# A four-block transformer step on one core: queries and keys of the first attention projected once and spread over partitions by DMAs, both halves of the null keys in one product

### What does this kernel compute?

```python
x = x + attn_a(layernorm(x))     # 16 heads of 8, window of 128 keys and every 64th key
x = x + ffn(layernorm(x))
x = x + attn_b(layernorm(x))     # 16 heads of 64, causal, 2 null keys, distance bias
x = x + ffn(layernorm(x))

# attn_a
qkv = (x @ Wqkv).reshape(b, s, 3, 16, 8)
q, k, v = qkv[:, :, 0], qkv[:, :, 1], qkv[:, :, 2]
att = softmax(where(mask, einsum('bshd,bthd->bhst', q, k) / sqrt(8), -inf))
y = einsum('bhst,bthd->bshd', att, v).reshape(b, s, d) @ Wproj

# attn_b, the part with the null keys
k = concatenate([null_k, k], axis=2);  v = concatenate([null_v, v], axis=2)
q, k = l2norm(q) * q_scale, l2norm(k) * k_scale
sim = einsum('bhid,bhjd->bhij', q, k) * 8 + bias
```

### Which lines change?

Keys and queries of the first attention are each projected once, with weights of 128 plain columns. ACT writes the high half, DVE the low half, both into a buffer `hl`. SyncE's queue stores `hl` to a buffer in DRAM (one DMA for the keys, one for the queries) and reads it back with three DMAs each, which put the rows of each group and half where the 96-row layout wants them. Projections that take part in it fall from 8 to 2 per sequence. For the null keys, high and low half of the key stand side by side in one operand `nkx`, so that two matmuls replace three; the two column groups of the result are added when DVE takes them out of PSUM. Matmuls of the first attention that went over 128 rows in the peaks now go over 96. The strings of letters and the offsets of all streams are replaced.

```diff
 LAG = {
-    "SP": {"F": 10, "P": 108, "Z": 116, "S": 80, "V": 32},
+    "SP": {"F": 261, "P": 108, "Z": 232, "S": 80, "V": 32},
     "POOL": {"F": 125, "P": 108, "Z": 116, "S": 80, "V": 32},
-    "PE": {"F": 96, "P": 85, "Z": 120, "S": 81, "V": 32},
-    "ACT": {"F": 94, "P": 84, "Z": 120, "S": 80, "V": 32},
-    "DVE": {"F": 113, "P": 98, "Z": 127, "S": 80, "V": 32},
+    "PE": {"F": 44, "P": 58, "Z": 106, "S": 81, "V": 32},
+    "ACT": {"F": 9, "P": 54, "Z": 101, "S": 62, "V": 32},
+    "DVE": {"F": 41, "P": 57, "Z": 105, "S": 80, "V": 32},
 }
...
+        kept = nc.dram_tensor("kept", [2, P, 2, S], F16).ap()
...
+                    def stack(dst, kind, parts, stacked):
+                        for r, part in enumerate(parts):
+                            sp.dma_start(dst[r * 32:(r + 1) * 32, :, :],
+                                         kept[kind].rearrange("(g p) k s -> p g k s", g=GR)[:, :, part, :]).then_inc(stacked, 16)
                     def front(n):
+                        if n == 8:
+                            sp.wait_ge(a_lo, at(a_lo, 1))
...
+                            sp.dma_start(kept[0], hl[:, 0:2, :]).then_inc(a_kept, 16)
+                        if n == 9:
+                            sp.wait_ge(a_lo, at(a_lo, 2))
...
+                            sp.dma_start(kept[1], hl[:, 2:4, :]).then_inc(a_qkept, 16)
+                        if n == 10:
+                            sp.wait_ge(a_kept, at(a_kept, 16))
+                            stack(ka4, 0, (0, 0, 1), a_stacked)
+                        if n == 11:
+                            sp.wait_ge(a_qkept, at(a_qkept, 16))
+                            stack(qa4, 1, (0, 1, 0), a_qstack)
...
-                            pool.wait_ge(a_stacked, at(a_stacked, g + 1))
+                            pool.wait_ge(a_stacked, at(a_stacked, STACKS))
...
                         if u == 0:
                             pe.wait_ge(va_ready, at(va_ready, 1))
+                            pe.wait_ge(a_qstack, at(a_qstack, STACKS))
...
-                        if 6 <= n < 14:
+                        if 6 <= n < 8:
                             a = n - 6
-                            kind, grp = 1 - a // 4, a % 4
                             pe.wait_ge(xl_ready, at(xl_ready, 1))
-                            if a > 1:
-                                pe.wait_ge(a_stacked, at(a_stacked, a - 1))
-                            product(PROJ_A[a % 2][:], wa4h[:, kind, grp, :], wa4l[:, kind, grp, :], xh_a[:], xl_a[:]
-                                    ).then_inc(a_proj, 1)
+                            product(PROJ_A[a][:], wa2h[:, 1 - a, :], wa2l[:, 1 - a, :], xh_a[:], xl_a[:]).then_inc(a_proj, 1)
...
-                                kk, kl_ = [x[:].rearrange("p (n h) -> p n h", n=NN)[:, :, 2 * b:2 * b + 2] for x in (nkh, nkl)]
-                                ins = product(oo, kqh[:, Q, b, s], kql[:, Q, b, s], kk, kl_, first=(i == 0 and b == 4 * hf))
+                                pe.matmul(oo[:, :, :, at_], kqh[:, Q, b, s], kk[:, :, :, of],
+                                          start=(i == 0 and b == 4 * hf), stop=False, skip_group_check=True)
+                                pe.matmul(o[:, :, at_], kql[:, Q, b, s], kk[:, 0, :, of], start=False, stop=False, skip_group_check=True)
...
-                        if 6 <= n < 14:
+                        if 6 <= n < 8:
                             a = n - 6
                             act.wait_ge(a_proj, at(a_proj, a + 1))
-                            if a > 1:
-                                act.wait_ge(a_stacked, at(a_stacked, a - 1))
-                            copy(ht[:, a % 2, :], PROJ_A[a % 2][:]).then_inc(a_hi, 1)
+                            copy(hl[:, 2 * a, :], PROJ_A[a][:]).then_inc(a_hi, 1)
...
-                            v.scalar_tensor_tensor(out=dst[:, grp, :], in0=ht[:, a % 2, :], scalar=lo_rows[:, 2 * kind:2 * kind + 1],
-                                                   in1=PROJ_A[a % 2][:], op0=ALU.mult, op1=ALU.add).then_inc(a_stacked, 1)
+                            v.tensor_tensor(hl[:, 2 * a + 1, :], PROJ_A[a][:], hl[:, 2 * a, :], ALU.subtract).then_inc(a_lo, 1)
...
-                        v.tensor_copy(tops[:, hf, :, :, 0:NN], Z0[:, 0:T * NN * HH].rearrange("p (i n h) -> p i h n", i=T, n=NN)
-                                      ).then_inc(b_null, 1)
+                        halves = Z0[:, 0:2 * T * NN * HH].rearrange("p (x n m) -> p m n x", x=2, n=NN)
+                        v.tensor_reduce(tops[:, hf, :, :, 0:NN].rearrange("p i h n -> p (i h) n"), halves, AX.X, ALU.add).then_inc(b_null, 1)
```

More of the change, by code:

```diff
@@ L57 @@
     "SP": (
-        "ZZZZZZZZZZZZZZZZZZZZZZZZZZZZZZZZZZZZZZZZZZZZZZZZZZZZZZZZZZFFFFFFFFFFFFFFFFFFFFFFFFFFFFFFFFFFFFFF"
+        "FZZZZZZZZZZZZZZZZZZZZZZZZZZZZZZZZZZZZZZZZZZZZZZZZZZZZZZZZZZFFFFFFFFFFFFFFFFFFFFFFFFFFFFFFFFFFFFF"
         "FFFFFFFFFFFFFFFFFFFFFFFFFFFFFFFFFFFFFFFFFFFFFFFFFFFFFFFFFFFFFFFFFFFFFFFFFFFFFFFFFFFFFFFFFFFFFFFF"
@@ L62 @@
     "POOL": (
-        "FFFFFFFFFFFFFFFFFFFFFFFFFFFFFFFFFFPPPPPPPPPPPPPPPPPPPPPPPPPPPPPPPFFFFFFFPPPFFFFFFPPPPPPPPPPPPPPP"
-        "PFFFFFFPPPPSSSSSSSSSSSSSSSSSSSSSSSSSSSSSSSSSSSSSSFFFFFFFFFFFFFFFFFFFFFFFFFFFFFFFFFFFFFFFFFFFFFFF"
-        "FFFFFFFFFFFFFFFFFFFFFFFFFFFFFFFFFFSSFFZZZZZZZZZZZZZZZZZZZZZZZZZZZZZZZZZZZZZZZZZZZZZZZZZZZZZZZZZZ"
+        "FFFFFFFFFFFFFFFFFFFFFFFFFFFFFFFFFFPPPPPPPPPPPPPPPPPPPPPPPPPPPPPPFFFFFFFPPFFFFFFFFFFFFPPPPPPPPPPP"
+        "PPPPPPPPPPPSSSSSSSSSSSSSSSSSSSSSSSSSSSSSSSSSSSSSSSSFFFFFFFFFFFFFFFFFFFFFFFFFFFFFFFFFFFFFFFFFFFFF"
@@ L66 @@
+        "FFFFFFFFFFFFFFFFFFFFFFFFFFFFFFFFFFFFFFZZZZZZZZZZZZZZZZZZZZZZZZZZZZZZZZZZZZZZZZZZZZZZZZZZZZZZZZZZ"
         "VVVVVVVVVVVVVVVV"),
     "PE": (
[L68 to L71, removed]
+        "FPFFFFZFFPFPZFPZZFSSFZZFFFZSSFZFFFFZFSSFFFZSSFZFFFZSSFFZSSVZSSFZSSFZFFSSVZSSFFFFVSSVFFFSSZZVSSVF"
@@ L72 @@
+        "FFZZVSSZVSSZZSSVFFFFFSSZVZSSFFFVSSFVSSVZZPPPPVFFFFFFFZZVZFZPPVPPZZPFFPZZPPPFPPZZZZZFPFPPFFPFPFFP"
+        "PZZZFPFFFPFFFPFFFPFFPFFFFPPFPFFPZZZFPFFFPFZZPFFFFFZPFFFPFFZFFFPFZFFFPFFFFZFPZFPFPZFPFPFFPFFZFFZF"
+        "FFPPPPFFFZFFPPFF"),
     "ACT": (
-        "PFPFFFZZPPFFPPFFFFPFFFFFFFFFPPPPPFFFFFFPFFFFFPPPPFPPFFFPPFFPPFFFFFFPPPFFFPPFFFZZZZZZZZZZZZZZZZPZ"
-        "PFFFSFFFSSFFFSSFFFSSFSFSSSFFSSFSSSFFFSSFFSFFZZZZZZZZZZZZZZSFFZSFFSFFSFFFSZSFSZSFFFSSFFFSSFFZZSFF"
-        "SSSZZFFFFSSFFFSPZZFFFSSZZFFPPPFFFFFFZZPPPPPZZPFFFFFFFFPPPFFPPFFZZZZZPPPPFFFFZZZPPPFFFFZZPFFFFFFP"
+        "SFFFSZZZZZZZZZZZZZZSSFFSZSSFFZSSZSSFFFFSSZZSSFFFSPSSZZSSFFSSFZZPPPZZPPZZPFFFFFFFFPZZPPPPPZZZZZPP"
@@ L76 @@
+        "ZZZPPPPFFFFFFFFPFFPPZZPFFPFFFFPPFFFFFFFFFFZZPFPPFFFPPFFFFFFPPFFFPPPFFFFFFPFFFFFFPFFFFFFPPPFFFPPF"
+        "FPPFFFFFFFFFFFFPPFFFPPFFFPPFFFPZZZZZZZZZZZZZZZZFFFPZPFFSFFSFSFFFSFFSFFSFFSFFSSSSFFSSFFFSSFSSFFFS"
         "VVVVVVVVVVVVVVVV"),
     "DVE": (
-        "ZPPFFPFFPFFPPPFFZZFFPPFFZZZPPFFPFFFFPFPZZPFFPPPFFFPFFFPFPFFZZZFFFPFFFZPPZFFFPPFFFZFFFFFFPPFZPPPZ"
-        "FFPZPPPZFFFPZFFFPPFZFFPPZPPFFFZZFFFZPPZZFFFZZZFFFFFFZFFFFZZVZZZFFFFFFZZZVZVZZVVFFFFFFFFFFFFFFFVF"
-        "FFFFVFFFVFFVFFFVFVFFPFFFVPFFVFPFFVPFFPVFFVFFFPPFPFPFPFFZZZZZZZZZZZZZZZZZSSSSSSSSSSSSSSSSSSSSSSSS"
+        "ZPZPPFFFFFFFZZZZZZZZZZFFFFFFZZVFFFFFFFFFFFFFFFZZFFFVFFZVFFFVVFFZZVVFFFFVFFVPFFFVVPVFFVPFVPPVVPPP"
@@ L81 @@
+        "PFFFFFFFFFPZZZZZZZZZZZZZZZZZZPPPZZFPPFPPFFFPPZZZFFPPFFPFFPFFPFFZZFFPFFPFFFFPFPPPFFPZZZFFFPFFFFZP"
+        "FFPFFFZFFFPZFFFPZFFFPFFFFFFZFPZFFPPPZPFFFPPPFFFZFPFFZFFFPPFFFPFFFZPFFFPZSSSSSSSSSSSSSSSSSSSSSSSS"
         "SSSSSSSSSSSSSSSS"),
@@ L190, in program @@
         wst_kv = kqh[:].rearrange("p k b s -> p (k b s)")[:, 0:4 * H * DB].bitcast(F32)
-        wa4 = scratch[:, 2048:3072].rearrange("p (k g c) -> p k g c", k=2, g=GR)
+        wa2 = scratch[:, 2048:2048 + 2 * D].rearrange("p (k c) -> p k c", k=2)
         wa_sb = scratch[:, 3072:3072 + 3 * D]
@@ L198, in program @@
         qa4 = half(front_space, 2 * S, 4 * S)
-        ht = half(front_space, 4 * S, 5 * S)
+        hl = half(front_space, 4 * S, 6 * S)
         prob_a = front_space[:, 4 * S:7 * S].rearrange("p (n s) -> p n s", s=S)
@@ L218, in program @@
         part_rows = sb("part_rows", [P, GR * REPS])
-        rep_rows = sb("rep_rows", [P, REPS])
         lift_rows = sb("lift_rows", [P, GR])
@@ L242, in program @@
         epsb = sb("epsb", [P, 4])
-        wa4h = sb("wa4h", [P, 2, GR, P], F16)
-        wa4l = sb("wa4l", [P, 2, GR, P], F16)
+        kept = nc.dram_tensor("kept", [2, P, 2, S], F16).ap()
+        wa2h = sb("wa2h", [P, 2, D], F16)
+        wa2l = sb("wa2l", [P, 2, D], F16)
         wavh = sb("wavh", [P, D], F16)
@@ L259, in program @@
         odd = sb("odd", [P, NN * H])
-        nkh = sb("nkh", [P, NN * H], F16)
-        nkl = sb("nkl", [P, NN * H], F16)
+        nkx = sb("nkx", [P, 2, NN * H], F16)
+        nkh, nkl = nkx[:, 0, :], nkx[:, 1, :]
         nv_sb = sb("nv_sb", [NROWS, 2, DB])
@@ L330, in program @@
         a_hi = sem("a_hi")
+        a_lo = sem("a_lo")
+        a_qstack = sem("a_qstack")
+        a_kept = sem("a_kept")
```

(54 more changed lines are left out.)

### What does the profiler show before the change?

The page is one execution under the profiler, slowest core; times in us unless marked ns, Lnnn a source line. Parts: engine busy times, 40 slices in busy tenths (PEclk is TensorE's granted clock), DMA queues, the critical chain, the costliest instruction groups (busy, mean ns, idle before and its releaser), DMA issues.

```text
span 2686.0 us, 84556 instructions
## 1 busy us (share of the span) xinstructions
PE 2507.0 (93%) x34932; PEld 1626.1 (61%) x34932; DVE 1964.2 (73%) x4280; ACT 1754.1 (65%) x2775; POOL 1471.4 (55%) x2448
## 2 busy tenths in 40 slices
PE   2769999999999999999999999999999999999977
PEld 0335757657575765757566575756657575665746
DVE  6358595977869587695958769596886959688572
ACT  1246757667675766768577676867767686776755
POOL 3024737556473755647375663746566374656455
PEclk9779999999999999999999999999999999999988
DMA  1000000000000000000000000000000000000000
GB/s 43 1 5 2 7 5 6 6 2 6 6 7 5 7 6 2 6 6 7 5 6 2 6 6 6 7 5 7 2 6 6 6 7 5 6 2 6 2 5 6
DMA packets 20567, 16.42 MB, mean 6 GB/s; under 512 B 1856, under 2 KB 19936, under 8 KB 20064
## 3 DMA queue, kind: packets, MB, share of 16 engines
q1 hardware_dynamic: 20192, 11.02, 1.4%
HBM read 6.82 MB, written 4.19 MB: 4 GB/s over the span
## 4 chain that ended last, share of the span: by engine, by line
PE 70%; DVE 14%; POOL 10%; ACT 3%; issue 2%; DVEq 0%
PE scores_b L1192 11%; POOL km L853 8%; PE out_a L1001 5%; PE scores_a L979 4%; PE peaks_a L943 4%; PE scores_a L982 3%; PE peaks_b L1258 3%; PE scores_b L542 3%; PE peaks_a L947 3%; PE peaks_b L1153 3%; PE scores_b L544 2%; PE scores_b L543 2%; DVE scratch L1619 2%; PE out_b L1224 2%; DVE tops L1638 2%
## 5 line engine op out<-in xcount | busy, mean ns | idle before, releaser
L899 POOL TENSOR_TENSOR pl<-scratch,ph 128x256 f16<-128x256 f32 x1280 | 818.6, 671 | 286.6 <-ACT ph L537 285.9
L853 POOL TENSOR_TENSOR km<-front_space,head_rows 96x256 f16<-96x256 f16 x512 | 302.5, 622 | 503.8 <-PE scores_a L982 378.4
L887 POOL TENSOR_TENSOR kql<-scratch,kqh 128x256 f16<-128x256 f32 x512 | 333.0, 684 | 394.2 <-ACT kqh L537 394.2
L1416 ACT ACTIVATE scratch<-scores_b 128x1024 f32<-128x1024 f32 x320 | 326.7, 1021 | 118.4 <-PE scores_b L1202 99.5
L1638 DVE TENSOR_REDUCE tops<-peaks_b 128x2 f32<-128x1024 f32 (+2 forms) x384 | 320.9, 864 | 77.5 <-PE peaks_b L1162 74.2
L1339 ACT ACTIVATE front_space<-scores_a 128x512 f32<-128x512 f32 x448 | 265.2, 592 | 162.9 <-PE scores_a L982 161.5
L1483 DVE TENSOR_REDUCE amin<-peaks_a 128x2 f32<-128x512 f32 (+1 forms) x448 | 307.0, 685 | 63.5 <-PE peaks_a L947 62.1
L537 ACT ACTIVATE ph<-scratch 128x1024 f16<-128x1024 f32 x320 | 338.0, 1056 | 17.2 <-PE out_b L1226 13.8
L1224 PE MATMUL out_b<-vbh,ph 128*128 128x65 f16 x2560 | 285.7, 194 | 0.0
L1226 PE MATMUL out_b<-vbh,pl 128*128 128x65 f16 x2560 | 285.1, 194 | 0.0
L1225 PE MATMUL out_b<-vbl,ph 128*128 128x64 f16 x2560 | 284.7, 193 | 0.0
(11 more groups left out here) (319 smaller groups left out, 6707.4 us busy)
## 6 DMA issues: line engine op xcount, KB each, us to landing
x_in<-in_L_attn_a_x SPq DMA_DIRECT2D x16, 256.0 KB, 2.9
out<-x_b SPq DMA_DIRECT2D x16, 256.0 KB, 2.3
kqh<-in_L_attn_b_Wkv SPq DMA_DIRECT2D x1, 1024.0 KB, 4.8
scratch<-in_L_attn_b_Wq SPq DMA_DIRECT2D x1, 512.0 KB
wout<-in_L_attn_b_Wout SPq DMA_DIRECT2D x1, 512.0 KB
scratch<-in_L_attn_a_Wqkv SPq DMA_DIRECT2D x1, 192.0 KB
nv_sb<-in_L_attn_b_null_kv SPq DMA_DIRECT2D x12, 4.0 KB
wproj<-in_L_attn_a_Wproj SPq DMA_DIRECT2D x1, 64.0 KB
```

The costliest lines, as they stand in the source:

```text
L853: ins = nc.gpsimd.tensor_tensor(km[0:ROWS, kt % 3, g * GR + j:g * GR + j + 2, :], ka4[0:ROWS, g, kt * P:(kt + 1) * P].unsqueeze(1).broadca ...
L887: ins = nc.gpsimd.tensor_tensor(kql[:, a % 8 // 4, pair_of(a), s], raw[:, a % 8, s], kqh[:, a % 8 // 4, pair_of(a), s], ALU.subtract)
L899: ins = nc.gpsimd.tensor_tensor(pl[:, f % RING, s], pf[:, f % 3, s], ph[:, f % RING, s], ALU.subtract)
L1416: act.activation(pf[:, f % 3, :], Z1[:], ACT.Exp).then_inc(b_exp, 1)
```

### How fast was the old version?

| | |
|---|---|
| time, median of 3 runs | 2687.88 us (2686.08 to 2690.68) |
| time of the profiled execution | 2687.76 us |
| its span in the trace | 2686.0 us |
| TensorE (PE) busy | 2507.0 us, 93% |
| VectorE (DVE) busy | 1964.2 us, 73% |
| ScalarE (ACT) busy | 1754.1 us, 65% |
| GpSimd (POOL) busy | 1471.4 us, 55% |
| chain that ended last | PE 70%, DVE 14%, POOL 10%, ACT 3%, issue 2% |

### What happened to the run time?

New time over old: 1.0357, so slower.

The changed kernel takes 2784.78 us (median of 4 runs, 2782.51 to 2787.22) against 2689.05 for the kernel before beside it: ratio 1.0357, 95% interval 1.034 to 1.0375. It is slower by 96 us, where 74 us less had been forecast.

What follows compares the result with a forecast made beforehand. TensorE was taken as the bound; 61 us from projections and 13 from null products made about 74 us saved, 2688 - 74 = 2614 us, range 2578 to 2655. Some 10 us at the ends stood against a shorter weight setup.

Steps and rivals of the forecast that it cites:

- TensorE bounds the kernel: In a middle window of one period TensorE is busy 163.77 of 168 us, so work removed from it saves nearly one for one.
- The projections give 61 us: Eight projections per sequence become two: 18 matmuls of 512 columns fewer at 0.21 us, 3.8 us a sequence, about 61 in 16.
- The 13 us of the null products: A third of the null products goes, 32 matmuls a sequence at about 0.026 us each: 0.8 us a sequence, 13 in all.
- The trip through DRAM takes 5 to 6 us and other streams fill it: Store and loads take 5 to 6 us before POOL masks the first keys; mid-run, other streams can fill TensorE if well ordered.
- Filling and draining lose some 10 us: At the run's ends, the once-exposed trip and wider offsets may lose some 10 us, against a few us of shorter weight setup.
- The rival, a trip bare on TensorE in each sequence, 2710 us: New order leaves the round trip uncovered, 16 times 6 us, about 96 against 74 saved: 2710 us; chance of slower 0.06.
- the 4.6 us forecast per sequence: TensorE's forecast saving in each sequence: 3.8 us from the projections and 0.8 us from the null products.

### Why was the prediction wrong?

The main cause of the slowdown is one DVE instruction that is held up by POOL (the hold). In the order that came with the change, the last addition of the last block, which reads both operands from SBUF, falls into a run of eight POOL subtractions and takes 4.26 us instead of 0.72. In the middle of the run TensorE then waits 3.57 us per sequence for a row minimum queued behind it on DVE, and in the sequence looked at its granted clock is 0.50 for some 3 us soon after. Letting that addition read one operand from PSUM brought the kernel from 2784.8 to 2700.5 us. Leaving it alone and starting POOL's run after it brought 2693.1. The kernel before takes 2689.

- **TensorE bounds the kernel: right.** With POOL's run behind the addition, 18 matmuls of 512 columns per sequence put back as ballast, their results unused, cost 58.6 us.
- **The projections give 61 us: right in size.** The same ballast shows it: 288 matmuls, 0.20 us each, where 0.21 had been read from the distance of starts. The 13 us of the null products were not measured alone; the two matmuls that now make such a product start every 0.055 us (908.02, 908.08, 908.13 us in the changed kernel), so the one that went from 4 to 8 columns costs no more than before.
- **The trip through DRAM takes 5 to 6 us and other streams fill it: half right.** In the changed kernel it took 7 us from the end of the keys' low half (1145.36 us) to POOL's first mask (1152.42): the keys' loads stand in SyncE's queue behind the store of the queries, whose low half came 3.1 us later. In the 13 middle periods TensorE never waited for it. But that needed the new order: with the new work in the old order the trip took 5.6 us (1161.53 to 1167.11), TensorE waited 113.9 us for POOL, which had stood at the DMA, and the kernel took 2817.2 us.
- **Filling and draining lose some 10 us: about right.** In the changed kernel it is 11 us, 2 up to the first output and 9 behind the fourteenth; with POOL's run put behind the addition it is 6.
- **The rival, a trip bare on TensorE in each sequence, 2710 us: the right sign, but not the mechanism of this kernel.** The old order with the new work shows it, with 8.1 us of waiting per sequence where 6 were forecast, and besides a hold of another DVE instruction (median 3.57 us instead of 1.12).
- **The step that failed: durations were carried over unchanged into a new order, and DVE, with 131 us of work in a period of 168, was taken as out of the way.** What left DVE and ACT was said to be worth little, the new order was charged only for filling, draining and cover, and the sum left TensorE's idle time of some 4 us per period as it was. But an instruction of DVE took 4.26 us under POOL's run and 0.69 with POOL's run behind it. TensorE's idle time went from 3.5 to 10.6 us per period (45 to 138 us in 13). With POOL's run put behind the addition it is 7.2 (94 us), and the busy time of the same matmuls is 37 us less, at a higher clock. Over the whole run the hold of this addition is worth 92 us, by that change, or 84, by reading one operand from PSUM.
- **What is left.** A normalisation of the last block is held in the same way, by POOL's masks. With the addition and this normalisation both reading from PSUM the kernel takes 2682.2 us, 68 more than forecast, and only 7 below the kernel before. Per period TensorE is busy 150.8 us in it, where the kernel before has 154.0, and idle 6.2, where that has 3.5 (1959.89 and 2001.88 us busy, in 2040.59 and 2047.26). So 3.2 of the 4.6 us forecast per sequence show as less busy time, and 2.7 of them go into more idle time: waits of at most 0.8 us each, spread over both attentions and both feed-forward blocks. The other 1.4 are not accounted for. Whether these come from the order or from the later keys stays open: the old work in the new order was not run.

The Trainium skill, in "SBUF — State Buffer", section "Who interferes with whom", says that a DVE instruction with two SBUF inputs contends with a GpSimd instruction that reads SBUF, since its second input comes through a shared read interface. This case agrees on who is hit: 4.26 us with both operands in SBUF under POOL's run, 0.69 with one in PSUM under it, 0.69 with both in SBUF and POOL at rest. The same page says that the loser blocks until the other's instruction is finished; here the addition spans seven POOL instructions that start 0.63 us apart, so the hold went far beyond one.

### What carries over to other kernels?

Before an instruction order is changed, look at which DVE instructions read only SBUF and where POOL's long runs will fall: an instruction that is cheap in the old trace may cost six times as much in the new one. In a trace, compare the same instruction's duration before and after, and not only waits and counts. Here an operand that comes out of PSUM anyway was left there, and the addition took 0.69 us under the same run of POOL; making POOL's run start behind it did as much. A wait that the profile puts down to one engine can also be another's: with the new work in the old order 34 us put down to POOL's masks were a wait for a DVE copy, as the kernel's own waits show.

### What did the runs show of the hardware?

- The long hold is not always there. In the kernel before, the same addition also ran inside a run of POOL subtractions and took 0.72 us. DVE and POOL of the kernel before:

```profile
1003.15 0.72 DVE L1477 TENSOR_TENSOR x_b<-pl,x_b 128x512 f32<-128x512 f32 x1
```

```profile
998.88 6.78 POOL L887 TENSOR_TENSOR kql<-scratch,kqh 128x256 f16<-128x256 f32 x10 [2.10 <-ACT kqh L537]
```

  There it started 0.5 us after the start of a POOL instruction, in the changed kernel 0.09 us after one. That alone does not decide: in the changed kernel the first feed-forward block's addition, of the same line and shape and with both operands in SBUF too, starts 0.06 us after the start of a POOL instruction, inside a run of 14, and takes 1.16 us. DVE and POOL of the changed kernel:

```profile
1127.32 1.16 DVE L1491 TENSOR_TENSOR x_f<-front_space,x_a 128x512 f32<-128x512 f32 x1
```

```profile
1126.62 9.57 POOL L915 TENSOR_TENSOR pl<-scratch,ph 128x256 f16<-128x256 f32 x14 [1.78 <-ACT ph L543]
```

  In both short cases the next POOL instruction is the one that is stretched: it and the one before it take 1.75 us, where two take 1.30 elsewhere in the same runs. In the long case the first seven of the eight keep their pace, and only the last is stretched (the last two take 1.74). So the addition seems to get in after one POOL instruction in the short cases and only before the last of the run in the long one. What decides between them was not tested.
- The hold cost TensorE more than the wait of 3.57 us: behind it the matmuls from 1036 to 1039 us ran at 0.43 us per 512 columns, at the lower of the two levels of the granted clock (1.2 GHz), where 0.22 is usual. The mean granted clock is 0.952 to 0.957 in the runs with the hold and 0.968 to 0.977 in those with POOL's start moved.
